# Gather walks of a four-layer graph network: five walks sum units of 1024 edges instead of 512

**Profile.** How to read it: one execution, slowest core, us unless ns; L and a number is a source line. 1 busy time by engine, 2 the same in 40 slices (tenths; PEclk the granted TensorE clock), 3 DMA queues, 4 the chain that set the end, 5 groups by cost and what they waited for, 6 DMA issues and landing times.

```text
span 8748.7 us, 117227 instructions
## 1 busy us (share of the span) xinstructions
PE 4121.6 (47%) x18072; PEld 3454.4 (39%) x18073; DVE 3957.7 (45%) x9693; ACT 1419.8 (16%) x3057; POOL 5901.5 (67%) x5941
## 2 busy tenths in 40 slices
PE   1344442455555555334455554444435545254453
PEld 1344332455444555101344444444434444244442
DVE  5434556566665666896122222222233333433334
ACT  1000001122224444574000000000010000000000
POOL 0577778777777710577777777777747777377774
PEclk7555555777775666556555555555555555555555
DMA  1211110555543333001122221111111112111111
GB/s 37 54 51 49 44 45 21 123 134 135 135 127 92 91 89 91 22 1 60 51 64 63 64 63 49 51 50 51 51 45 52 52 52 52 38 52 52 52 52 46
DMA packets 364723, 548.61 MB, mean 63 GB/s; under 512 B 124102, under 2 KB 217114, under 8 KB 364650
## 3 DMA queue, kind: packets, MB, share of 16 engines
q0 software_dynamic: 186368, 330.08, 15.3%
q1 hardware_dynamic: 148330, 190.56, 7.3%
q10 hardware_dynamic: 29952, 27.28, 1.3%
HBM read 448.36 MB, written 99.13 MB: 63 GB/s over the span
## 4 chain that ended last, share of the span: by engine, by line
issue 25%; PE 21%; DVE 18%; POOL 18%; DVEq 10%; DMA 6%; ACT 1%; SPq 0%; POOLq 0%; ACTq 0%
PE PS L685 19%; POOL GATHERED L571 11%; POOL list_dram L591 7%; DVE H L1540 3%; DVEq L307 3%; DVE OH L1244 3%; DVEq L311 2%; DVE OH L1238 2%; DMA GATHERED<-row_tab,IDX 2%; PE PS L751 2%; DMA GATHERED<-gat_tab,IDX 1%; DMA GATHERED<-typed_b_tab,IDX 1%; DVE EX L1465 1%; DVE T L1082 1%; DVEq L56 1%
## 5 line engine op out<-in xcount | busy, mean ns | idle before, releaser
L685 PE MATMUL PS<-GATHERED,OH 128*128 128x128 f32 (+1 forms) x10240 | 2586.3, 434 | 2930.3 <-issue 991.2
L685 PEld LDWEIGHTS PS<-GATHERED,OH 128*128 128x128 f32 x10240 | 2257.8, 325 | 3317.7 <-issue 1624.6
L571 POOL DMA_INDIRECT GATHERED<-row_tab,IDX x2496 | 2461.3, 986 | 1239.4 <-issue 936.4
L591 POOL DMA_INDIRECT list_dram<-REC_NOW,PLACE_NOW x832 | 968.5, 1164 | 287.7 <-issue 249.0
L571 POOL DMA_INDIRECT GATHERED<-typed_b_tab,IDX x832 | 822.2, 988 | 261.3 <-issue 228.0
L571 POOL DMA_INDIRECT GATHERED<-typed_tab,IDX x832 | 817.1, 982 | 253.6 <-issue 236.8
L571 POOL DMA_INDIRECT GATHERED<-gat_tab,IDX x832 | 785.0, 944 | 253.8 <-issue 227.9
L751 PE MATMUL PS<-IDENT,GATHERED 128*128 128x128 f32 x3328 | 595.7, 355 | 474.6 <-DMA GATHERED<-gat_tab,IDX 334.5
L1244 DVE TENSOR_SCALAR OH<-IOTA,DSTF,WF 128x128 f32 x2048 | 584.7, 359 | 418.9 <-issue 387.5
L1260 DVE TENSOR_TENSOR X<-X,PS 128x128 f32 x512 | 147.2, 288 | 1362.6 <-PE PS L685 1362.3
L751 PEld LDWEIGHTS PS<-IDENT,GATHERED 128*128 128x128 f32 x3328 | 536.5, 186 | 533.6 <-issue 533.5
(11 more groups left out here) (251 smaller groups left out, 4092.2 us busy)
## 6 DMA issues: line engine op xcount, KB each, us to landing
gat_rows<-GATHERED SPq DMA_DIRECT2D x208, 264.0 KB
GATHERED<-gat_rows SPq DMA_DIRECT2D x208, 264.0 KB
GATHERED<-row_tab,IDX POOLq DMA_INDIRECT x2496, 2.5
ROWI<-dst_rows ACTq DMA_DIRECT2D x208, 128.0 KB
ROWI<-dst_rows SPq DMA_DIRECT2D x208, 128.0 KB
list_dram<-REC_NOW,PLACE_NOW POOLq DMA_INDIRECT x832
GATHERED<-gat_tab,IDX POOLq DMA_INDIRECT x832
GATHERED<-typed_tab,IDX POOLq DMA_INDIRECT x832, 2.5
```

The lines of the kernel that those rows point to most:

```text
L571: pool.indirect_dma_start(out=rows, out_offset=None, in_=table, in_offset=bass.IndirectOffsetOnAxis(ap=IDX[:, k:k + 1], axis=0),).then_inc ...
L591: pool.indirect_dma_start(out=list_dram, out_offset=bass.IndirectOffsetOnAxis(ap=PLACE_NOW[:, now + t:now + t + 1], axis=0), in_=REC_NOW[: ...
L685: last = mm(bank(to + p)[:, 0:r.shape[1]], onehots_(p, t), r, start=(t == 0), stop=(t == CT - 1))
```

**Old kernel.**

| | us |
|---|---|
| time, median of 3 runs (8747.68 to 8755.3) | 8750.12 |
| the profiled execution, its own time | 8750.47 |
| its span in the profile | 8748.7 |
| TensorE busy / VectorE busy / ScalarE busy / GpSimd busy, whole span | 4121.6 / 3957.7 / 1419.8 / 5901.5 |
| walk l0: 832 gathers, GpSimd busy | 886.8 |
| walk l2b, stretch 5282 to 6367: TensorE / VectorE / GpSimd busy | 526.03 / 251.70 / 822.22 |
| walk l3a, stretch 6450 to 7498: TensorE / VectorE / GpSimd busy | 515.97 / 361.91 / 787.08 |
| shortest and median gather instruction in l3a and in l2b | 0.940 and 0.944 |
| one-hot of 512 columns (tensor_tensor), mean, unweighted walks | 0.689 to 0.696 |
| weighted one-hot of 128 columns (tensor_scalar), mean | 0.359 |

**Reference program.**

```python
h = jnp.maximum(_layernorm(x, axis=-1), 0.0)
x = x + _L0_gnn_ref(h, edge_index, ...)   # support = segment_sum(xt[s], r)
x = x + _L1_gnn_ref(h, edge_index, ...)   # attention: segment_max, segment_sum
x = x + _L2_gnn_ref(h, edge_index, edge_type_4, ...)
#   aggA = segment_sum(x[src] * m, dst);  aggB = segment_sum(x[dst] * m, src), per edge type
x = x + _L3_gnn_ref(h, edge_index, edge_weight, ...)
#   twice: out = segment_sum(h[s] * norm[:, None], d), norm = dinv[s] * w * dinv[d]
```

**Change tried.** Units of 1024 edges (8 tiles) in l0, l2, l2b, l3a and l3b: 104 units in place of 208 chunks. The gathers keep slots of 512, so that a unit takes two of the four slots, which are freed together; TensorE waits for each slot of the unit by itself. The comparison is one instruction of 1024 columns. Where a unit crosses into a second block, the one-hots of the second block are made right behind the first ones, ahead of the sums, and their products go to banks 5 and 6. The one-hots lie in other buffers (T, EX, OH). In l3a and l3b the one-hots carry no weight any more: ScalarE multiplies the gathered rows by the weights in place, one instruction per tile, and TensorE waits for that. The walk gb keeps chunks of 512. Tables of the units' blocks are made beside those of the chunks.

```diff
+    WCT, WCR = 2 * CT, RING // 2
+    NWCH = NT // WCT
...
+                self.ct, self.ring, self.nch = (WCT, WCR, NWCH) if wide else (CT, RING, NCH)
+                self.slots = self.ct // CT
...
+        def onehots_in_t(k):
+            return lambda p, t=0, n=1: T[:, ((2 * k + p) * WCT + t) * P:((2 * k + p) * WCT + t + n) * P]
+
+        def wide_onehot(p, t=0, n=1):
+
+            return EX[:, (p * WCT + t) * P:(p * WCT + t + n) * P]
+
+        def wide_second(p, t=0, n=1):
+
+            return EX[:, (2 * WCT + t) * P:(2 * WCT + t + n) * P] if p == 0 else OH[:, t * P:(t + n) * P]
+
+        NARROW, IN_T, IN_EX = (onehot, second), (onehots_in_t(0), onehots_in_t(1)), (wide_onehot, wide_second)
...
         @block.tensor
+                def sums(rows, ready, k, p, to=0, onehots_=places[0], slot_ready=None):
+
+                    pe.wait_ge(ready, k + 1)
+                    for t in range(wk.ct):
+                        if slot_ready and t % CT == 0:
+                            slot_ready(t // CT)
+                        r = rows(t)
+                        last = mm(bank(to + p)[:, 0:r.shape[1]], onehots_(p, t), r, start=(t == 0), stop=(t == wk.ct - 1))
+                    return last
...
+                    sums(lambda t: rows(u, t), wk.onehot, c, u % 2,
+                         slot_ready=(lambda s: rows_ready(i, wk.slots * u + s)) if wk.slots > 1 else None).then_inc(wk.sums, 1)
                     with others(u % sets):
...
+                        k = crossed(u % sets)
+                        sums(lambda t: rows(u, t), wk.second_onehot, k, u % 2, 5, places[1]).then_inc(wk.more_sums, 1)
...
-            aggregate("l3a", gathered("l3a"), gathered_row)
+            aggregate("l3a", weighed("l3a"), gathered_row)
...
         @block.scalar
+            def weighed_rows(name):
+
+                wk = walks[name]
+                first_indices(wk, SRCF)
+
+                def chunks(i, last_):
+                    for u in range(RING):
+                        c = RING * i + u
+                        hold(act, wk.gathered[u], 16 * CT * (i + (wk.rounds * NIT + 1)))
+                        for t in range(CT):
+                            rows = G3[:, u * CT + t, 0:D]
+                            last = nc.scalar.activation(rows, rows, ACT.Copy, scale=WF[:, bass.ds(c * CT + t, 1)])
+                        last.then_inc(row_weighed, 1)
+                        if not last_:
+                            next_indices(wk, SRCF, i, u)
...
         @block.vector
+            chunk_table(RANGEF, RANGES, NCH)
+            chunk_table(RANGEF_WIDE, RANGES_WIDE, NWCH)
...
-            def onehots(c, b, p, weights=None, column=DSTF, to=onehot):
-
-                if weights is None:
-                    return v.tensor_tensor(to(p, 0, CT).rearrange("p (t w) -> p t w", t=CT),
...
-                for t in range(CT):
-                    last = v.tensor_scalar(onehot(p, t), IOTA[:, bass.ds(b * P, P)], DSTF[:, bass.ds(c * CT + t, 1)],
-                                           weights[:, bass.ds(c * CT + t, 1)], ALU.is_equal, ALU.mult)
-                return last
...
+                def onehots(c, b, p, to=places[0]):
+
+                    n = wk.ct
+                    return v.tensor_tensor(to(p, 0, n).rearrange("p (t w) -> p t w", t=n),
                                            IOTA[:, bass.ds(b * P, P)].rearrange("p (o w) -> p o w", o=1)
+                                           .to_broadcast([P, n, P]),
+                                           column[:, bass.ds(c * n, n)].rearrange("p (t o) -> p t o", o=1)
+                                           .to_broadcast([P, n, P]), ALU.is_equal)
...
+                            onehots(c + 1, block_values((u + 1) % sets)[2], 1 - p).then_inc(wk.onehot, 1)
+                            with others((u + 1) % sets):
+                                b = within(block_values((u + 1) % sets)[2] + 1, NB)
+                                onehots(c + 1, b, 1 - p, places[1]).then_inc(wk.second_onehot, 1)
...
+                        dve.nop(nofuse=True).then_inc(wk.free, wk.slots)
```

More of the change, by code:

```diff
@@ L113, in program @@
     dst_rows = dram("dst_rows", (NT * P,), I16)
-    range_dram = [dram(f"range_dram{k}", (NCH, 2)) for k in range(2)]
+    range_dram, range_src_dram, range_wide_dram = (dram(f"range_{n}", (k, 2)) for n, k in
+                                                   (("dram", NCH), ("src_dram", NWCH), ("wide_dram", NWCH)))
     ctx = ExitStack()
@@ L141, in program @@
         RANGES = sb("RANGES", [1, REGS * NCH], I32)
-        RANGES_SRC = sb("RANGES_SRC", [1, REGS * NCH], I32)
+        RANGES_WIDE = sb("RANGES_WIDE", [1, REGS * NWCH], I32)
+        RANGES_SRC = sb("RANGES_SRC", [1, REGS * NWCH], I32)
         REC = sb("REC", [P, 2 * NT])
@@ L206, in program @@
         RANGEF = T[0:1, 4 * RSZ:4 * RSZ + 4 * NCH]
+        RANGEF_WIDE = T[0:1, 4 * RSZ + 4 * NCH:4 * RSZ + 4 * NCH + 4 * NWCH]
         s_in = sem("s_in")
@@ L226, in program, with __init__ @@
         class Walk:
-            def __init__(self, n, gathers=True, adds=True, rounds=0, gathered=None):
+            def __init__(self, n, gathers=True, adds=True, rounds=0, gathered=None, wide=True):
+                self.ct, self.ring, self.nch = (WCT, WCR, NWCH) if wide else (CT, RING, NCH)
+                self.slots = self.ct // CT
                 self.free = sem(f"free_{n}")
@@ L242, in __init__ @@
                 self.more_added = sem(f"more_added_{n}")
+                self.second_onehot = sem(f"second_onehot_{n}")
         walks = {"l0": Walk("l0"), "g1": Walk("g1", adds=False), "ga": Walk("ga", gathers=False, adds=False),
-                 "gb": Walk("gb", gathers=False), "l2": Walk("l2")}
+                 "gb": Walk("gb", gathers=False, wide=False), "l2": Walk("l2")}
         walks["l3a"] = Walk("l3a", rounds=1, gathered=walks["l0"].gathered)
@@ L262, in program @@
         adm_ready = sem("adm_ready")
-        second_onehot, second_sums, second_added = (sem(f"second_{n}") for n in ("onehot", "sums", "added"))
         v_made = sem("v_made")
@@ L678, in _, with aggregate @@
             read, blocks, block_values, others, third, crossed = ranges(pe, RING)
-            def sums(rows, ready, k, p, to=0, onehots_=onehot):
-                pe.wait_ge(ready, k + 1)
-                for t in range(CT):
-                    r = rows(t)
-                    last = mm(bank(to + p)[:, 0:r.shape[1]], onehots_(p, t), r, start=(t == 0), stop=(t == CT - 1))
-                return last
-            def aggregate(name, rows_ready, rows, table=RANGES, parts=((NIT, None, None),), sets=1, two=False):
-                wk = walks[name]
+            def aggregate(name, rows_ready, rows, table=RANGES_WIDE, parts=((NIT, None, None),), sets=1, places=IN_EX):
+                wk = walks[name]
+                def sums(rows, ready, k, p, to=0, onehots_=places[0], slot_ready=None):
[6 more added lines that the diff above has]
+                    return last
                 def chunk(i, u, beside):
-                    c = RING * i + u
-                    rows_ready(i, u)
+                    c = wk.ring * i + u
+                    if wk.slots == 1:
+                        rows_ready(i, u)
                     if sets == 1:
@@ L698, in chunk @@
                     hold(pe, wk.added, c + 1)
-                    sums(lambda t: rows(u, t), wk.onehot, c, u % 2).then_inc(wk.sums, 1)
+                    sums(lambda t: rows(u, t), wk.onehot, c, u % 2,
+                         slot_ready=(lambda s: rows_ready(i, wk.slots * u + s)) if wk.slots > 1 else None).then_inc(wk.sums, 1)
                     with others(u % sets):
[L701 to L710, removed]
+                        k = crossed(u % sets)
+                        sums(lambda t: rows(u, t), wk.second_onehot, k, u % 2, 5, places[1]).then_inc(wk.more_sums, 1)
+                        with third(u % sets):
+                            with pe.Fori(1, more) as w:
                                 sums(lambda t: rows(u, t), wk.more_onehot, before + w, u % 2).then_inc(wk.more_sums, 1)
@@ L713, in chunk @@
                     if beside:
-                        beside(i, u)
+                        beside(i, wk.slots * u)
                 start = 0
@@ L718, in aggregate @@
                     with pe.Fori(0, n) as j:
-                        for u in range(RING):
+                        for u in range(wk.ring):
                             chunk(j + start, u, beside)
@@ L726, in gathered, with weighed @@
                 return lambda i, u: hold(pe, walks[name].gathered[u], 16 * CT * (i + (walks[name].rounds * NIT + 1)))
+            def weighed(name):
+                return lambda i, u: hold(pe, row_weighed, RING * i + (u + 1 + (walks[name].rounds - 1) * NCH))
             def gathered_row(u, t):
-                return G3[:, u * CT + t, 0:D]
+                return G3[:, u * WCT + t, 0:D]
             dense("l0", 1, W0T[:, :])
@@ L780, in _ @@
```

(93 more changed lines are left out.)

40 lines of the change are left out of this document (22 added, 18 removed).

**Effect.** The kernel now needs 1.5% more time.

| | before | after |
|---|---|---|
| time, median of 6 runs, us | 8747.83 (8745.01 to 8755.3) | 8878.7 (8869.69 to 8879.99) |
| ratio | | 1.0147, 95% interval 1.0134 to 1.016 |
| span of the profiled execution, us | 8748.7 | 8872.8 |
| busy: TensorE / VectorE / ScalarE / GpSimd, us | 4121.6 / 3957.7 / 1419.8 / 5901.5 | 4068.5 / 3613.5 / 1902.3 / 6002.6 |

A forecast was written before the change was run, and what follows sets the result against it. The prediction took GpSimd's gathers to bound the five walks. Longer holds summed to +335 us, taken as +280 for a kinder phase, plus 20 for the ring and 5 for the second table: 9055 us, range 8930 to 9190.

The forecast's parts named there:

- the limit and the hold: Five walks: bound by GpSimd's gathers, 1.25 us each; a VectorE operation on two tensors holds a gather up to its end.
- an operation on two tensors: Walks: only such VectorE operations hold gathers; 256 comparisons cost 35 us in l2b, l3a's weighted tensor_scalar one-hots nothing.
- the size of one hold: Five walks: 104 units at 0.75 us plus 48 second comparisons at some 0.3 us, 92 us per walk.
- so that each catches at least one: Five walks: each comparison, about 1.38 us, outlasts the 1.25 us between gathers and so always holds up a gather.
- even phase: Five walks: comparisons beginning evenly between gather starts, on average about 0.75 us of hold each.
- the prediction's check: l2b before the change: an even phase gives 49 us of stretches, against 35 us measured.
- The phase: Five walks: it may be kinder than even, as before, so +280 us was taken instead of +335.
- Half the ring freed at once: Five walks: GpSimd may wait for slots freed two at a time; 20 us added for all walks.
- The count of 11.2 us: Crossing units: 4.6 + 2 + 4 + 0.6 us to release, against 11.2 until GpSimd wants the slot, 12 with delays.
- The start: Kernel start: 5 us added for the second table.
- The way to faster that was ruled out: Walks: gaps at VectorE's chunk release vanish, wide comparisons hold no longer; some 25 us less per walk, 8630 us; faster 5%.

**Why the prediction was right about the direction and wrong about the size.**

The forecast was 9055 us, range 8930 to 9190; 8878.7 us were measured, 131 us over the kernel before, where 307 were forecast.

**What was right: the limit and the hold.** The main cause of the 131 us is that each of VectorE's comparisons that make the one-hots holds up a gather of GpSimd until the comparison's own end, and that the change made them longer (0.69 to 1.23 us) and brought them into two walks (l3a and l3b) that had 2 us of stretched gathers each. Every walk is bound by the start-to-start time of the gathers, 0.94 us of instruction and 0.30 us of issue. The number that shows it: with each comparison of 1024 columns made as two of 512, everything else left alone, the kernel took 8771.03 us, 108 of the 131 us less, and with each made as eight tensor_scalar of 128 columns (0.30 us each) 8697.51 us, 181 us less, though VectorE was then busy for 297 us in the stretch of l2b instead of 227. The Trainium skill, page "SBUF — State Buffer", section "Who interferes with whom", says that a VectorE instruction with two SBUF inputs contends with a GpSimd instruction that reads SBUF; the same page of the Trainium skill, section "Summary: rules for kernel authors", says that of the two the second to issue is blocked until the first finishes. By that rule each gather caught would wait for the end of the comparison; the trace agrees: a comparison that began 0.13 us ahead of a gather ended 0.81 us before the gather did, and the gather took 1.91 us instead of 0.94. The section of the Trainium skill named first adds that tensor_tensor had not been seen to stall DMAs, since making descriptors needs the other interface (marked there as inferred). For these indirect gathers, which take their row numbers from SBUF, the measurement decides otherwise.

**What was too narrow: "an operation on two tensors".** The prediction tied the hold to operations on two tensors, because the weighted tensor_scalar one-hots of l3a "cost nothing". They cost 2 us. With tensor_scalar in all five walks 352 gathers began inside one and were held to its end, 0.08 us each, and in l0 of the changed kernel a tensor_scalar of 832 columns, 0.65 us long, made a gather last 1.34 us. A tensor_scalar of 128 columns is cheap because it is short. What does hold nothing is another kind: a reduction of 832 columns, 1.02 us long, and the additions of 0.29 us that read PSUM.

**The step that failed: the size of one hold.** The prediction charged 0.75 us for the first comparison of a unit and 0.3 us for the second of a pair, 92 us per walk. Measured are 40 to 46 us (in l2b 830.8 us busy less 832 x 0.944): over the four walks l2 to l3b, 0.38 us for a first or only comparison and 0.06 us for a second. Two terms of that step were mis-sized.

The first is the length. A comparison of 1024 columns was taken as twice the 0.69 us of one of 512, 1.38 us, longer than the 1.25 us between gathers, "so that each catches at least one". It measured 1.22 to 1.23 us, and one that begins just behind a gather's start stretches no other. The trace of the kernel before had a tensor_tensor of 832 columns, 1.025 us long; a straight line through that and the 0.69 us at 512 gives 1.22 us at 1024.

The second is the last 0.13 us of a comparison. A gather that waited ended 0.82 us behind the comparison (the median of the 307 that began with over 0.2 us of it left), while one left alone takes 0.94 us, so each hold costs 0.13 us less than its length. The prediction had both numbers and didn't subtract them. By its even phase, a comparison of length L stretches the gathers by (L - 0.13)² / (2 x 1.25) us on average: for 1.38 us that is 0.63 and not 0.75, for 1.23 us it is 0.48, and for the 256 comparisons of 0.69 us in the kernel before it is 33 us in all, where 32 and 37 were measured. So the 49 us of the prediction's check were over the 35 us measured for that reason, and not because the phase was kinder. It is also why the second of a pair costs so little: a gather held by the first ends 0.82 us behind it, the next begins 0.30 us later, and then about 0.1 us of the second are left.

**The phase is a smaller part.** Of the 0.48 us by an even phase 0.38 were measured. Sorted by how long after a gather's start the comparison began, the 411 first or only comparisons of the four walks (counts and means worked out from the trace; an even phase would put 82 into each row) are:

| began after a gather's start, us | comparisons | mean stretch of the gathers under it, us |
|---|---|---|
| 0 to 0.25 | 99 | 0.02 |
| 0.25 to 0.5 | 109 | 0.24 |
| 0.5 to 0.75 | 66 | 0.47 |
| 0.75 to 1.0 | 56 | 0.69 |
| over 1.0 | 81 | 0.75 |

The stretch grows one for one with the phase, as a hold up to the comparison's end must. The last row falls short of that because a gather that begins within about 0.03 us behind the comparison's start isn't held. So l3a and l3b lost 39 and 40 us instead of 90, l2 and l2b 15 and 9 instead of 55, l0 16 instead of 45.

**Which part of the change costs what.** In l3a and l3b it is two things. With ScalarE's weighing alone put into the kernel before, so that their one-hots become comparisons of 512 columns (0.69 us) in place of four tensor_scalar (0.36 us each), the kernel took 8802.8 us (+53), and the two walks lost 25 and 23 us. With that part alone undone in the changed kernel it took 8798.12 us (-81), and they gained 36 and 37. ScalarE's work itself isn't what costs: with tensor_scalar comparisons and the weighing left in, l3a took 1046.5 us, and l2b, which has no weighing, 1045.9. The rest is width: with each comparison made in two pieces of 512 columns the changed kernel took 8771.03 us, 108 less. The two gains are more than 131 together, since both act in l3a and l3b, and since the shorter pieces left l0, l2 and l2b with less than they lost before the change.

**Half the ring freed at once, 20 us forecast: nothing.** The prediction expected GpSimd to wait for room, as a unit frees two of the four slots only at its end. GpSimd's idle time inside a walk is 253 to 256 us in both kernels, 0.30 per gather. The count of 11.2 us from the last gather to a crossing unit's release had 6 us of products in it, 2 for the unit's second half and 4 for the second block. They took 4.56 us in the changed kernel's timeline (TensorE's first line below; the second is the addition of the second block, 4.79 us after the products began):

```profile
5835.83 4.56 PE L714 MATMUL PS<-GATHERED,EX 128*128 128x128 f32 x24 [3.98 <-DMA GATHERED<-typed_b_tab,IDX]
...
5840.62 0.29 DVE L1305 TENSOR_TENSOR X<-X,PS 128x128 f32 x1 [2.10 <-PE PS L714]
```

With the 4.6 us from gather to products and 0.29 us for the addition that is 9.7 us to the release, and GpSimd wants the slot after 11.2 (nine starts of gathers, 1.25 us apart).

**The start, 5 us forecast: 12.6.** The second table of blocks took 3.6 us on VectorE, part of what was forecast. The rest came from the loads at the kernel's start, which were not priced at all. The chains of waits of the kernel before and of the changed kernel (start, duration, what) show the load of x on its queue at 15.08 and 22.01 us:

```profile
15.09 15.08 SPq L423
```

```profile
17.37 22.01 SPq L444
```

VectorE's copies of the prepared weights begin 9.4 us later (at 87.56 and not 78.20 us). The change also cut the loads of the destinations, which stand ahead of x on that queue, in another way. The four traces with the new loads show 21.7 to 22.1, the two with the old ones 15.0 and 15.1. So the longer load goes with them; that they are the cause, and by what property, was not tried.

**The way to faster that was ruled out** rested on gaps that the profile puts down to VectorE's release of a chunk. They were 0.30 us like all others, and no walk's idle time moved by more than 3 us. But a faster kernel did lie close by: units of 1024 with the comparisons as tensor_scalar of 128 columns are 52 us faster than the kernel before (0.9942, 0.9926 to 0.9959). Its walks differ from those of before by -29, -25, -29, +7 and +8 us (l0, l2, l2b, l3a, l3b), which their stretches account for to within 3 us, so the wider units need have no part in it; the same comparisons at 512 were not run.

**What to carry to other kernels.**

Where GpSimd's indirect DMAs set the pace, VectorE's busy time is the wrong measure. See in a trace which of VectorE's instructions beside the gathers hold one up (here comparisons, scans and tensor_scalar out of SBUF did, a reduction and additions out of PSUM didn't), and count for each how far it reaches beyond the next gather's start, less what a gather would have taken beyond that point anyway. One wide instruction in place of two can cost more than it saves: the same comparisons in pieces of 0.69 and of 0.30 us gave back 108 and 181 us here. For an estimate take the length from a row of that size or a line through two sizes, not twice that of half the size. And where a check of the formula on known rows misses (49 us against 35 here), look for the missing term before you call it luck.

**What the runs showed of the hardware that was not expected.**

- A tensor_tensor comparison of 1024 columns took 1.23 us and one of 512 0.69 us: not proportional, 0.53 us for the second 512 columns.
- tensor_scalar of 128 columns from the int16 node numbers stretched gathers to 1.08 us at most: 6 to 8 us per walk unweighted (0.297 us each, eight in a row), 4 to 5 us weighted, eight in a row, and 2 us weighted, four in a row (0.359 us each, the kernel before). It holds a gather to its own end, as a tensor_tensor does; one of 1024 columns stretched them up to 2.00 us.
- A TENSOR_REDUCE of 832 columns, 1.02 us long, and VectorE's additions with one operand in PSUM, 0.29 us long, held no gather in l0 to l3b of the changed kernel (118 gathers began inside such an addition, and none lasted over 0.01 us longer than 0.944).
- GpSimd gets in between two VectorE instructions that follow each other at once. In the changed kernel's timeline below, the first comparison of the pair ends at about 5822.37 and the gather 0.81 us later, at 5823.18, while the second still runs until 5823.51:

```profile
5821.15 2.36 DVE L1297 TENSOR_TENSOR EX<-IOTA,REC 128x1024 f32 x2 [1.13 <-issue]
5821.89 1.29 POOL L594 DMA_INDIRECT GATHERED<-typed_b_tab,IDX  x1 [0.30 <-issue]
```

- The granted TensorE clock in the walks rose from 0.50 (l2b) and 0.53 (l3a) to 0.62 of full speed with sums of 1024 edges and second blocks right behind them (0.50 in l3a with the weighing alone at 512), a mean that lies between the levels of 1.2 and 2.4 GHz. TensorE didn't set the pace, so this bought nothing.
